# Cross-attention with a routed expert network on one core: register waits at the end, a new order for the last token tile's routing, rows read by fours, idle products

## The chip, the cores and the metric

The kernel runs on one core of one Trainium2 chip, which is trn2. The metric is the device time of one execution in microseconds (us); what counts is the median of several runs. The profile is of one execution. TensorE, VectorE, ScalarE and GpSimd compute; SyncE only issues DMAs here. In the rows of the profile these engines are called PE, DVE, ACT, POOL and SP; "PEld" is TensorE's loading of weights, and a "q" behind an engine's name is its instruction queue (sequencer).

## The reference

```
x = x + xattn(layernorm(x), ctx_512)        # 16 x 64 tokens of 256, 16 heads
x = x + ffn(layernorm(x))

def ffn(x):                                 # 16 experts, the best 4 per token
    logits = x @ router_w.T + expert_bias
    scores = softmax(logits)
    top_w, top_idx = top_k(scores, 4)
    top_w = top_w / sum(top_w)
    act = silu(x @ gate_proj) * (x @ up_proj)     # per expert, 256 -> 224
    out = act @ down_proj                         # per expert, 224 -> 256
    return sum(out[top_idx] * top_w)
```

Everything is float32. The attention's weights are multiplied into each other first, so that a step needs only one projection in front and one behind.

## The kernel before

The 1024 tokens are T = 8 token tiles of 128. Attention runs as eight steps, one per token tile. Each step of TensorE does the scores (`score`, L1065), the transposes of the normalised scores (`transposed`, L1075), the products with the context (`attend`, L1088), and `project` (L1102, eight products of 128x256) for the token tile of the step before. Between them stand `route` (L1113), `logits` (L1123) and `ranks` (L1133, L1134) of the token tile two steps back. An argument t or i counts token tiles from 0, so the last ones are T - 2 = 6 and T - 1 = 7. The routing of one token tile goes through several engines:

- `residual` on VectorE (from L703) adds the projection to x and starts the second layer norm; `rstd2` on GpSimd (L364) takes the inverse root; `norm2` (L720) writes the normalised rows and signals `l2_done`.
- `route` transposes them, `xt2` on ScalarE copies them, `logits` multiplies with the router's weights (`lg_done`).
- `router` on VectorE (from L729) finds the four best experts and their one-hot matrix MT (`mt_done`); `top` on GpSimd (L373) takes the powers for the softmax, and `weights` (VectorE, ending at L763) makes the weights from them.
- `ranks` counts, per expert, the tokens ahead; `tally` (VectorE, L782 to L791) makes from it PLACE, the four rows of each token in the HBM tensor `rows`, and advances RUN, the count per expert (`rk_read`).
- `place` on GpSimd (L385) writes the normalised token with its weights to these four rows, one indirect DMA each (`sent`).

The experts run over "expert tiles" of 128 rows of `rows`, all of one expert. The first PH = 8 of them (0 to 7) are the first 128 rows of experts 0 to 7 and need no table. From tile 8 on the first row and the expert come from a table that is made when the last token tile is tallied: `tiles_of_experts` (from L865) and `first_rows_of_tiles` (to L894) on VectorE, `tables` on TensorE (L1177 to L1180), and `tables` on VectorE, which copies the results to TABR (first rows, L900), TAB (experts, L901) and MASK (L904). `tab_ready` reaches 4 with the copy at L901. There are 39 tiles in this run; "used" is this number, read from the table.

One expert tile is: `load` on SyncE (L295), `turn` (L1194, transposes), `gate_up` (L1205), `turn_act` (L1218) and `down` (L1229) on TensorE; `rows_t`, `index`, `silu` (L583) and `act_t` on ScalarE; `weight` (L828), `product` (L837) and `weigh` (L847) on VectorE; `add` on GpSimd (L415), an accumulating indirect DMA into `out` for even tiles and into a second tensor `odd` for odd ones (`added`). TensorE is software-pipelined: in one turn it does `turn(k+1)`, `gate_up(k)`, `turn_act(k-1)`, `down(k-2)`; for the first eight tiles `fore(k)` is the first half of this and `aft(k)` the second.

The order on each engine is the order of the code; there is no scheduler. Engines meet in semaphores only. Tiles 8 to 31 run in a loop of three groups of UN = 8 (on TensorE at L1288), and the rest, 32 to 38 here, in a part with a branch per tile (L1290). At the start of each group TensorE loads the ten expert numbers that the group needs into registers, with one instruction of line 231:

```
def steps(q, ks):
    e = experts(mybir.EngineType.PE, UN * q + ks[0] - BEHIND, len(ks) + BEHIND)
    for k in ks:
        turn(q, k + 1)
        gate_up(q, k, e[k - ks[0] + BEHIND])
        turn_act(q, k - 1)
        down(q, k - BEHIND, e[k - ks[0]])
```

In the part with branches `steps(q, (k,))` is called per tile and loads three. SyncE loads first rows in the same way (line 224), eight at a time in the loop. `scattered(T)` on SyncE waits until all writes of `place` have landed.

At the end SyncE reads `odd` (L330) and ScalarE reads `out` (L632), each in four chunks of 256 KB, VectorE adds them (L953), and both engines store. Before the reads each engine waits for the last odd or even add. How many there are depends on "used", and is found by a list of 24 compare-and-branch pairs, one for each possible number (L324 and L629).

## Time and profile before

| | us |
|---|---|
| median of three runs | 271.15 (269.78 to 271.21) |
| the profiled execution | 269.85 |
| its span, first to last instruction | 268.0 |
| TensorE busy | 231.3 (86%) |
| ScalarE busy | 127.4 (48%) |
| VectorE busy | 117.5 (44%) |
| GpSimd busy | 113.3 (42%) |

The span falls into five stages: loads and the multiplied weights to about 30 us; attention to about 129; the first eight expert tiles with the last token tile's routing between them to about 155; the other expert tiles to about 246; the last adds and the sum of the two halves to 268. A group in the profile is named by line, engine and operation; a wait is put down to the instruction that released it. The granted clock is that of TensorE, where 1.00 is 2.4 GHz and 0.50 is 1.2 GHz. "Issue" is time in which nothing shown was waited for.

### The profile page before, as it was taken

How to read it: one execution, taken by the hardware profiler on the slowest of the kernel's cores; microseconds unless marked ns; L12 is line 12 of the kernel's file. 1: busy time of each engine (PE TensorE's matmuls, PEld its weight loads, DVE VectorE, ACT ScalarE, POOL GpSimd, SP SyncE). 2: the span in 40 equal slices, each digit the busy share in tenths (PEclk: the TensorE clock that was granted, in tenths of full speed). 3: DMA queues.
4: the chain of work that ended last, by engine and by line, in shares of the span. 5: the costliest groups of instructions: out<-in, count | busy, mean ns of one | idle time of the engine just before them, and what ended most of it. 6: DMA issues, size and time to landing. Idle time of an engine off the chain costs nothing.

```text
span 268.0 us, 6658 instructions
## 1 busy us (share of the span) xinstructions
PE 231.3 (86%) x2010; PEld 171.9 (64%) x2011; DVE 117.5 (44%) x415; ACT 127.4 (48%) x497; POOL 113.3 (42%) x101
## 2 busy tenths in 40 slices
PE   8769979999999999959799789989999999999000
PEld 6768857888888788845566456656665666666000
DVE  0453461455767658581676322323332332333004
ACT  1517276796867868692243234433443443443000
POOL 2151000011834627255287645554644655645500
PEclk9979999999999999995999999999999999999855
DMA  7999999999822113045122695544543554244477
GB/s 252 370 414 409 288 359 440 403 227 235 308 80 75 63 44 107 22 144 175 36 79 93 83 219 103 102 68 78 99 76 66 89 85 60 34 44 56 45 216 259
DMA packets 22367, 42.92 MB, mean 160 GB/s; under 512 B 3664, under 2 KB 17104, under 8 KB 21840
## 3 DMA queue, kind: packets, MB, share of 16 engines
q1 hardware_dynamic: 13456, 29.75, 35.1%
q0 software_dynamic: 7152, 8.68, 18.6%
q10 hardware_dynamic: 1728, 4.10, 4.2%
q8 instruction: 16, 0.26, 0.4%
q14 instruction: 15, 0.12, 0.2%
HBM read 28.33 MB, written 15.11 MB: 162 GB/s over the span
## 4 chain that ended last, share of the span: by engine, by line
PE 67%; DMA 11%; ACT 7%; DVE 6%; issue 4%; SPq 3%; POOL 1%; ACTq 1%; POOLq 0%; DVEq 0%
PE bank L1205 20%; PE bank L1229 11%; PE bank L1047 11%; ACT WORK L501 5%; DMA STAGE<-wq 5%; PE bank L1088 3%; PE bank L1065 3%; PE bank L1075 3%; PE bank L1194 3%; PE bank L1102 3%; PE bank L1218 3%; DMA out<-WORK,IDX 3%; PE bank L991 2%; DMA M<-out 2%; PE bank L1024 1%
## 5 line engine op out<-in xcount | busy, mean ns | idle before, releaser
L1205 PE MATMUL bank<-WGU,XNT 128*128 (+1 forms) x156 | 65.2, 541 | 0.0
L385 POOL DMA_INDIRECT rows<-XE,PLACE x32 | 31.8, 993 | 35.2 <-DVE PLACE L791 27.7
L415 POOL DMA_INDIRECT out<-WORK,IDX x20 | 31.2, 1560 | 28.4 <-ACT IDX L563 20.8
L1229 PE MATMUL bank<-STAGE,CA 112*128 (+1 forms) x156 | 40.0, 380 | 0.0
L501 ACT ACTIVATE WORK<-bank,NM 128x64 f32<-128x64 f32 x128 | 38.0, 349 | 3.5 <-DVE NM L680 3.4
L415 POOL DMA_INDIRECT odd<-WORK,IDX x19 | 29.5, 1555 | 19.2 <-ACT IDX L563 9.2
L1205 PEld LDWEIGHTS bank<-WGU,XNT 128*128 128x128 f32 x156 | 26.5, 190 | 14.5 <-issue 14.5
L437 ACT ACTIVATE XNT<-bank 128x256 f32<-128x256 f32 (+1 forms) x44 | 17.7, 403 | 34.3 <-PE bank L1194 34.2
L837 DVE TENSOR_TENSOR WORK<-WORK,bank 128x224 f32<-128x224 f32 x39 | 15.1, 387 | 41.4 <-ACT WORK L583 41.2
L1102 PE MATMUL bank<-N,WORK 128*128 128x256 f32 x128 | 32.8, 403 | 0.4 <-ACT WORK L437 0.4
L583 ACT ACTIVATE WORK<-bank 128x224 f32<-128x224 f32 x39 | 13.9, 357 | 37.2 <-PE bank L1205 37.2
L501 ACT ACTIVATION_READ_ACCUMULATOR WORK<-bank,NM 128x1 f32 x128 | 31.1, 243 | 0.0
L1047 PE MATMUL bank<-XNT,M 128*128 128x128 f32 x256 | 31.1, 276 | 0.0
L1047 PEld LDWEIGHTS bank<-XNT,M 128*128 128x128 f32 x256 | 29.8, 192 | 0.1
L1229 PEld LDWEIGHTS bank<-STAGE,CA 112*128 112x128 f32 x156 | 26.5, 190 | 2.3
L1102 PEld LDWEIGHTS bank<-N,WORK 128*128 128x128 f32 x128 | 23.9, 197 | 4.6 <-ACT WORK L437 1.0
L847 DVE TENSOR_SCALAR WORK<-bank,WC 128x256 f32<-128x256 f32 x39 | 18.9, 483 | 13.9 <-PE bank L1229 13.5
L437 ACT ACTIVATE WORK<-bank 128x512 f32<-128x512 f32 x32 | 18.9, 615 | 5.8 <-PE bank L1088 5.4
L1218 PEld LDWEIGHTS bank<-CN,WORK 128*112 128x112 f32 x78 | 10.2, 134 | 15.3 <-issue 14.8
L364 POOL TENSOR_TENSOR RSTD<-VE,MH 128x1 f32<-128x1 f32 x8 | 4.8, 603 | 35.3 <-DVE VE L709 35.3
L1194 PE MATMUL bank<-CN,XNF 128*128 128x128 f32 x80 | 15.9, 280 | 4.1 <-DMA XNF<-rows 2.9
L680 DVE TENSOR_REDUCE NM<-bank 128x8 f32<-128x512 f32 x16 | 10.3, 686 | 20.0 <-PE bank L1065 20.0
(128 smaller groups left out, 298.5 us busy)
## 6 DMA issues: line engine op xcount, KB each, us to landing
WGU<-wgu SPq DMA_DIRECT2D x1, 7168.0 KB, 29.0
XNF<-rows SPq DMA_DIRECT2D x40, 136.5 KB, 2.3
STAGE<-wd SPq DMA_DIRECT2D x1, 3584.0 KB, 35.5
rows<-PADR SPq DMA_DIRECT2D x1, 2184.0 KB, 24.1
STAGE<-wq SPq DMA_DIRECT2D x4, 512.0 KB, 15.5
STAGE<-woT SPq DMA_DIRECT2D x2, 1024.0 KB, 20.5
WORK<-kcqT_a SPq DMA_DIRECT2D x2, 512.0 KB, 9.2
X<-x ACTq DMA_DIRECT2D x2, 512.0 KB, 9.2
```

The source lines that it names most:

```text
L385: gp.indirect_dma_start(out=rows, out_offset=bass.IndirectOffsetOnAxis(ap=PLACE[:, t % XB, k:k + 1], axis=0), in_=XE[:, t % XB, :], in_off ...
L415: gp.indirect_dma_start(out=out if j % 2 == 0 else odd, out_offset=bass.IndirectOffsetOnAxis(ap=IDX[:, j % UN:j % UN + 1], axis=0), in_=YW ...
L437: return act.activation(dst, src, ACT.Copy)
L501: act.activation(PR[:, b, to, :], bank[2 + b][:, q * L:(q + 1) * L], ACT.Exp, bias=NM[:, b, q:q + 1], accum_out=SM[:, b, to:to + 1]).then_ ...
L837: dve.tensor_tensor(AC[:, j % 2, :], SG[:, j % 2, :], bank[2 + j % 2][:, F:2 * F], ALU.mult).then_inc(act_done, 1)
L847: dve.tensor_scalar(YW[:, j % UN, :], bank[4 + j % 2][:, 0:D], WC[:, j % UN:j % UN + 1], None, ALU.mult).then_inc(scaled, 1)
L1047: last = pe.matmul(bank[g][:, q * P:(q + 1) * P], M[:, c, h:h + 2, :].rearrange("p h d -> p (h d)"), XNT[:, c, bass.ts(t, P)], start=(c == ...
L1102: m = pe.matmul(bank[6][:, 0:D], CT[:, q, :], N[:, q, :], start=(q == 0), stop=(q == NP - 1))
L1194: last = pe.transpose(bank[0][:, c * P:(c + 1) * P], XG[:, j % UN, c * P:(c + 1) * P], IDN)
L1205: last = pe.matmul(bank[2 + j % 2][:, 0:2 * F], XGT[:, j % 2, c, :], WGU[:, bass.ds(e, 1), c, :].rearrange("p a f -> p (a f)"), start=(c = ...
L1218: last = pe.transpose(bank[1][0:FH, c * P:(c + 1) * P], AC[:, j % 2, c * FH:(c + 1) * FH], IDN)
L1229: last = pe.matmul(bank[4 + j % 2][:, 0:D], ACT_T[:, j % 2, c, :], WD[:, bass.ds(e, 1), c, :].rearrange("p a f -> p (a f)"), start=(c == 0 ...
```

## The change

Six edits are in the diff:

1. **Register waits.** ScalarE and SyncE compute the number of even or odd adds times 16 from "used" (`adds`) into a register, and wait for the semaphore against it. The lists of compares are gone.
2. **Rows by fours.** SyncE loads four first rows and issues tiles 8 to 11, then five more and issues tiles 12 to 16; only then it loads "used" and enters its loop, one group later.
3. **The routing of token tiles 6 and 7.** TensorE does ranks(6) ahead of fore(0), in another PSUM bank (1 instead of 6) and without the wait for x1_done; route(7) comes behind fore(1), logits(7) behind aft(1), ranks(7) behind aft(2). GpSimd does three of the four writes of place(6) ahead of top(7), instead of two. ScalarE does silu(0, 1) and the rows of tile 2 ahead of xt2(7).
4. **VectorE in the same stretch.** All eight `weight` copies go first; tally(6) comes ahead of residual(7); product(0, 0) stands between residual(7) and norm2(7); two `weigh` stand ahead of `tiles_of_experts`; `tables` comes right behind weigh(0, 2), ahead of product(0, 5) and weigh(0, 3).
5. **Idle products.** In the last attention step TensorE does four products of zeros between the two `transposed` and two ahead of `attend`, into bank 0, where nobody reads them.
6. **TensorE's loop** calls `steps` per tile, so that it loads three expert numbers per tile instead of ten per group.

```diff
+        def adds(used, a):
+            return (((used & (P - 1)) + (1 - a)) >> 1) * 16
...
             sp.wait_ge(tab_ready, 4)
+            row = first_rows(mybir.EngineType.SP, PH, UN // 2)
+            scattered(T)
+            for j in range(UN // 2):
+                load(PH // UN, j, row[j])
+            row = first_rows(mybir.EngineType.SP, PH + UN // 2, UN // 2 + 1)
+            for j in range(UN // 2, UN + 1):
+                load(PH // UN, j, row[j - UN // 2])
             used = tiles_used(mybir.EngineType.SP)
-            row = first_rows(mybir.EngineType.SP, PH, 1)[0]
-            scattered(T)
-            load(PH // UN, 0, row)
-            with sp.Fori(PH // UN, SURE) as q:
+            with sp.Fori(PH // UN + 1, SURE) as q:
                 steps(q, range(UN))
...
-            closed(1)
+            sp.wait_ge(added[1], sp.to_reg(adds(used, 1)))
...
-            place(T - 2, range(0, TOPK // 2))
+            place(T - 2, range(0, TOPK - 1))
             top(T - 1)
-            place(T - 2, range(TOPK // 2, TOPK))
+            place(T - 2, range(TOPK - 1, TOPK))
...
             steps(0, (0,))
+            rows_t(0, 2)
+            index(0, 2)
+            silu(0, 1)
             xt2(T - 1)
-            for k in range(1, PH - 1):
+            act_t(0, 0)
+            for k in range(2, PH - 1):
...
-            for n in range(UN * SURE, NT + 1):
-                with act.If(used == n):
-                    act.wait_ge(added[0], nth_add(0, n - 1 - (n - 1) % 2))
+            act.wait_ge(added[0], act.to_reg(adds(used, 0)))
...
-            for k in range(3):
+            for k in range(PH):
                 weight(0, k, k)
             router(T - 2)
             weights(T - 2)
+            tally(T - 2)
             residual(T - 1)
+            product(0, 0)
             norm2(T - 1)
-            tally(T - 2)
-            product(0, 0)
+            product(0, 1)
             router(T - 1)
-            product(0, 1)
+            product(0, 2)
             tally(T - 1)
             weights(T - 1)
-            weight(0, 3, 3)
-            product(0, 2)
+            product(0, 3)
             weigh(0, 0)
+            weigh(0, 1)
             tiles_of_experts()
-            weight(0, 4, 4)
-            product(0, 3)
-            weigh(0, 1)
+            product(0, 4)
             first_rows_of_tiles()
-            weight(0, 5, 5)
-            product(0, 4)
             weigh(0, 2)
-            weight(0, 6, 6)
+            tables()
             product(0, 5)
             weigh(0, 3)
-            tables()
-            weight(0, 7, 7)
             product(0, 6)
...
-                pe.matmul(bank[6][:, D + P:D + P + E], TRI[:, :], MT[:, :], start=True, stop=True)
+                at = bank[1 if t == T - 2 else 6]
+                pe.matmul(at[:, D + P:D + P + E], TRI[:, :], MT[:, :], start=True, stop=True)
...
+            def idle(n):
+                for _ in range(n):
+                    pe.matmul(bank[0][:, 0:D], ZERO[:, 0:P], ZERO[:, :], start=True, stop=True)
...
                 transposed(i, 0)
+                if i == T - 1:
+                    idle(4)
...
                 ranks(i - 2)
+                if i == T - 1:
+                    idle(2)
                 attend(i)
...
             for q in range(3, NP):
                 project(T - 1, q)
+            ranks(T - 2)
             fore(0)
+            fore(1)
+            route(T - 1)
+            aft(1)
+            logits(T - 1)
+            fore(2)
+            aft(2)
             pe.wait_ge(x1_done, T)
-            ranks(T - 2)
-            route(T - 1)
-            fore(1)
-            logits(T - 1)
-            aft(1)
-            fore(2)
             ranks(T - 1)
-            aft(2)
             fore(3)
...
             with pe.Fori(PH // UN, SURE) as q:
-                steps(q, range(UN))
+                for k in range(UN):
+                    steps(q, (k,))
```

The instructions as each engine has them show three of the places. First TensorE, from the last five projections of token tile 7 on; L1133 and L1134 are `ranks`, L1113 is `route`, L1123 `logits`. Before:

```order
L1102 MATMUL bank<-N,WORK 128x256 x5
L1194 MATMUL bank<-CN,XNF 128x128 x2
L1205 MATMUL bank<-WGU,XNT 128x448 x2
L1133 MATMUL bank<-MT,TRI 128x16
L1134 MATMUL bank<-MT,ONES 128x16
L1113 MATMUL bank<-CN,XE 128x128 x2
L1194 MATMUL bank<-CN,XNF 128x128 x2
L1205 MATMUL bank<-WGU,XNT 128x448 x2
L1123 MATMUL bank<-RW,XN2C 128x16 x2
L1218 MATMUL bank<-CN,WORK 112x128 x2
L1194 MATMUL bank<-CN,XNF 128x128 x2
```

In the changed kernel (`turn` is L1203 there, `gate_up` L1214, `turn_act` L1229, `route` L1112, `logits` L1122):

```order
L1101 MATMUL bank<-N,WORK 128x256 x5
L1133 MATMUL bank<-MT,TRI 128x16
L1134 MATMUL bank<-MT,ONES 128x16
L1203 MATMUL bank<-CN,XNF 128x128 x2
L1214 MATMUL bank<-WGU,XNT 128x448 x2
L1203 MATMUL bank<-CN,XNF 128x128 x2
L1214 MATMUL bank<-WGU,XNT 128x448 x2
L1112 MATMUL bank<-CN,XE 128x128 x2
L1229 MATMUL bank<-CN,WORK 112x128 x2
L1122 MATMUL bank<-RW,XN2C 128x16 x2
L1203 MATMUL bank<-CN,XNF 128x128 x2
L1214 MATMUL bank<-WGU,XNT 128x448 x2
```

ranks(6) is now ahead of the first gate_up, route(7) behind the second instead of the first, and logits(7) directly behind one turn_act.

Second VectorE, around the copies of the table. COPY is `weight`, TENSOR_TENSOR on WORK and a bank is `product`, TENSOR_SCALAR on WORK is `weigh`. Before:

```order
L894 TENSOR_TENSOR BACK<-NEXT,FROM 128x128
L828 COPY WC<-XNF 128x1
L837 TENSOR_TENSOR WORK<-WORK,bank 128x224
L847 TENSOR_SCALAR WORK<-bank,WC 128x256
L828 COPY WC<-XNF 128x1
L837 TENSOR_TENSOR WORK<-WORK,bank 128x224
L847 TENSOR_SCALAR WORK<-bank,WC 128x256
L900 CAST TABR<-bank 1x128
L901 CAST TAB<-bank 1x119
L904 TENSOR_SCALAR MASK<-bank,CN 128x128
L828 COPY WC<-XNF 128x1
```

In the changed kernel:

```order
L898 TENSOR_TENSOR BACK<-NEXT,FROM 128x128
L851 TENSOR_SCALAR WORK<-bank,WC 128x256
L904 CAST TABR<-bank 1x128
L905 CAST TAB<-bank 1x119
L908 TENSOR_SCALAR MASK<-bank,CN 128x128
L841 TENSOR_TENSOR WORK<-WORK,bank 128x224
L851 TENSOR_SCALAR WORK<-bank,WC 128x256
```

Between the end of the table's making (BACK) and its copy (TABR) stood two products, two weighs and two copies; now one weigh stands there.

Third SyncE, from the store of token tile 7 on; L224 loads first rows, L231 loads "used". Before:

```order
L280 DMA out<-X 128x256
L231 TENSOR_LOAD TAB
L224 TENSOR_LOAD TABR
L295 ISA
L295 DMA XNF<-rows 128x273
L314 UNCONDITIONAL_BRANCH
L314 ISA
L224 TENSOR_LOAD TABR
L292 REGISTER_ALU
L295 ISA
L295 DMA XNF<-rows 128x273
```

In the changed kernel:

```order
L284 DMA out<-X 128x256
L224 TENSOR_LOAD TABR
L299 ISA
L299 DMA XNF<-rows 128x273
L299 ISA
L299 DMA XNF<-rows 128x273
L299 ISA
L299 DMA XNF<-rows 128x273
L299 ISA
L299 DMA XNF<-rows 128x273
L224 TENSOR_LOAD TABR
L299 ISA
```

Four DMAs (tiles 8 to 11) now follow the first load of registers; before there was one, and the second came behind the loop's load.

## Rows read from the trace of the kernel before

**Rows 1.** Chain of waits at the loop's ends: start us, us, engine, tile, line, count
```profile
176.69 1.50 PE bank L1205 x4
...
180.43 1.55 PE bank L1205 x4
...
200.15 1.50 PE bank L1205 x4
...
203.65 1.55 PE bank L1205 x4
```

**Rows 2.** Timeline of TensorE: start, us, engine, line, operation, count, [idle before <-releaser]
```profile
118.89 0.66 PE L1075 MATMUL bank<-CN,WORK 128*128 128x128 f32 x4 [1.71 <-DVE WORK L690]
...
120.41 1.98 PE L1088 MATMUL bank<-WORK,KR 64*64 64x512 f32 x8 [0.83 <-ACT WORK L437]
...
123.59 2.91 PE L1102 MATMUL bank<-N,WORK 128*128 128x256 f32 x6 [0.16 <-ACT WORK L437]
...
128.95 0.38 PE L1194 MATMUL bank<-CN,XNF 128*128 128x128 f32 x2
...
132.54 0.44 PE L1113 MATMUL bank<-CN,XE 128*128 128x128 f32 x2 [1.67 <-DVE XE L720]
...
152.28 0.44 PE L1194 MATMUL bank<-CN,XNF 128*128 128x128 f32 x2 [1.65 <-DMA XNF<-rows]
...
156.52 0.43 PE L1194 MATMUL bank<-CN,XNF 128*128 128x128 f32 x2 [1.21 <-DMA XNF<-rows]
...
225.80 0.38 PE L1194 MATMUL bank<-CN,XNF 128*128 128x128 f32 x2
```

**Rows 3.** Stretches: length, busy us (count) per engine, granted clock, DMA share, GB/s
```profile
119.60:126.20 6.60, 5.63 (x18) 3.17 (x19) 1.57 (x10) 2.46 (x8) 3.42 (x4) 0.50 0.67 203
134.00:150.00 16.00, 15.92 (x74) 10.22 (x73) 10.69 (x53) 6.16 (x22) 12.12 (x11) 1.00 0.32 84
```

**Rows 4.** Chain of waits at the end, ScalarE's queue
```profile
255.41 0.04 ACTq L629
...
258.21 0.35 ACTq L632
```

**Rows 5.** Chain of waits in an undisturbed attention step
```profile
68.19 2.69 PE bank L1102 x12
```

**Rows 6.** Timeline of VectorE and GpSimd between attention and tile 8
```profile
125.73 0.96 POOL L385 DMA_INDIRECT rows<-XE,PLACE  x1 [0.30 <-issue]
...
127.76 1.04 POOL L373 TENSOR_TENSOR X<-NAT,D 128x4 f32<-128x4 f32 x1 [1.07 <-issue]
...
129.92 0.41 DVE L703 TENSOR_TENSOR X<-bank,X 128x256 f32<-128x256 f32 x1
...
132.94 0.22 DVE L791 TENSOR_REDUCE PLACE<-OR 128x4 int32<-128x64 f32 x1
...
133.98 1.04 POOL L385 DMA_INDIRECT rows<-XE,PLACE  x1 [2.01 <-DVE PLACE L791]
...
139.84 0.28 DVE L865 TENSOR_TENSOR CMP<-RUN,CN 128x128 f32<-128x128 f32 x1
...
143.73 0.29 DVE L894 TENSOR_TENSOR BACK<-NEXT,FROM 128x128 f32<-128x128 f32 x1
...
148.26 0.27 DVE L900 CAST TABR<-bank 1x128 int32<-1x128 f32 x1
```

**Rows 7.** TensorE's register loads, line 231: count, ns min/median/max, first and last start
```profile
L231 PEldq TENSOR_LOAD <-TAB x2: 494/1614/2733, 152.8 to 153.5; - x2
...
L231 PEldq TENSOR_LOAD <-TAB x2: 769/776/782, 224.1 to 226.7; - x2
```

**Rows 8.** DMA issues near 118 us and at 144.01: KB, us to landing
```profile
XNF<-rows SPq DMA_DIRECT2D x3, 136.5 KB, 2.2
...
rows<-XE,PLACE POOLq DMA_INDIRECT x1, 3.5
```

**Rows 9.** Line 415, the adds, over the whole span
```profile
DMA to landing us min/median/max: 3.3/3.8/4.9
```

More of the change, by code:

```diff
@@ L320, in _ @@
                             steps(q, (k,))
-            def closed(a):
-                for n in range(UN * SURE, NT + 1):
-                    with sp.If(used == n):
-                        last = n - 1 - (n - 1 - a) % 2
-                        sp.wait_ge(added[a], nth_add(0, last))
-            closed(1)
+            sp.wait_ge(added[1], sp.to_reg(adds(used, 1)))
             for c in range(CH):
@@ L626, in _ @@
                             tail(q, k)
-            for n in range(UN * SURE, NT + 1):
-                with act.If(used == n):
-                    act.wait_ge(added[0], nth_add(0, n - 1 - (n - 1) % 2))
+            act.wait_ge(added[0], act.to_reg(adds(used, 0)))
             for c in range(CH):
@@ L781, in tally @@
                 dve.wait_ge(rk_done, t + 1)
-                dve.tensor_tensor(RK[:, :], bank[6][:, D + P:D + P + E], RUN[:, :], ALU.add).then_inc(rk, 1)
+                at = bank[1 if t == T - 2 else 6]
+                dve.tensor_tensor(RK[:, :], at[:, D + P:D + P + E], RUN[:, :], ALU.add).then_inc(rk, 1)
                 dve.wait_ge(rk, 2 * t + 1)
-                dve.tensor_tensor(RUN[:, :], bank[6][:, D + P + E:D + P + 2 * E], RUN[:, :], ALU.add).then_inc(rk_read, 1)
+                dve.tensor_tensor(RUN[:, :], at[:, D + P + E:D + P + 2 * E], RUN[:, :], ALU.add).then_inc(rk_read, 1)
                 dve.tensor_tensor(OR[:, :, :], OH[:, :, :], RK[:, :].unsqueeze(1).to_broadcast([P, TOPK, E]),
@@ L1216, in turn_act @@
                     pe.wait_ge(at_evac, g)
+                else:
+                    pe.wait_ge(rk_read, T - 1)
                 for c in range(2):
```

3 lines of the change are left out of this document (2 added, 1 removed).

## The prediction

> **What bounds the kernel now.** I read the granted clock by stretches first, then TensorE's timeline for every place where it sits idle, then VectorE's and GpSimd's for what it waited for there, and last the end of the chain of waits. From tile 9 on TensorE sets the pace, an even 2.82 us per tile from 180.43 to 200.15 [rows 1]. So what can be had lies in three other places.
>
> The hand-over from attention to experts. In the last attention step TensorE waits 1.71 us for the normalised scores and then 0.83 us for ScalarE [rows 2]. Behind that the granted clock is 0.50, the lower level of 1.2 GHz, from 119.6 to 126.2 us [rows 3]: attend(7) takes 1.98 us, and the eight projections run from 123.59 to 128.95. Then TensorE waits 1.67 us for the normalised last token tile (l2_done), 1.65 us for the rows of tile 8 and 1.21 us before tile 9 [rows 2]. Tile 8 is the first whose place comes out of the routing table. The chain to it is l2_done, logits, ranks, tally, table, TABR, a load of row numbers, a DMA.
>
> The loop over full groups of eight: the first gate_up of a group starts 3.74 and 3.50 us after the last one of the group before [rows 1].
>
> The end: the last add has landed when ScalarE's compares begin at 255.41, and its first read of the sums is issued at 258.21 [rows 4].
>
> **The change part by part. Idle products.** One pass of a 128x256 product at full clock is 2.69/12 = 0.224 us [rows 5], and a product has two. idle(4) is 1.79 us in a gap of 1.71, idle(2) 0.90 us in a gap of 0.83. The second transposes come 0.1 late, which ScalarE hides, since it copies their result only when its table load is over; attend(7) starts about 0.2 late. If the clock stays at 2.4 GHz, attend takes 1.0 instead of 1.98, and projections with logits 16 x 0.224 + 0.4 (an estimate for four short passes) = 4.0 instead of 128.95 - 123.59 = 5.4. TensorE is through at 128.95 + 0.2 - 1.0 - 1.4 = 126.75. From below: if zeros don't hold the clock, the 0.2 is lost and nothing comes back. I take the gain, since a shortage of products is all that stands ahead of the fall in the rows.
>
> **The new order up to l2_done.** Little of that 2.2 us gets through, since the last token tile hangs on GpSimd. place(5) holds it until 125.73 + 0.96 = 126.69, and top(6) starts 1.07 later because the logits were late [rows 6]; now it starts at once. Behind it come weights(6) and, new here, tally(6) ahead of residual(7): four operations of about 0.2 like the one in [rows 6], 0.8. residual(7) starts at 129.92 - 1.06 + 0.8 = 129.65, and l2_done comes 0.2 to 0.3 earlier, at about 132.3. TensorE meanwhile does ranks(6), gate_up(0) and now gate_up(1). It is idle from about 130.45: a wait of 1.9 instead of 1.67, with a whole turn and gate_up (1.7 us) more behind it. The eight weight() copies now ahead of router(6) wait for the load of tile 7; if that lands after logits(6) near 124.6, GpSimd covers up to 1.3 us of it, being held until 126.69 anyway.
>
> **From there to the table.** logits(7) no longer stands behind gate_up(1), but ranks(7) stands behind gate_up(2) and down(0), so its result is only some 0.2 earlier, as is weights(7). The table begins at 139.84 before [rows 6]; now weigh(1), which waits for down(1), and product(3) stand ahead of it: about 140.4. It takes the same 4.2 us (139.84 to 143.73 + 0.29, a product and a weigh included), 4.2 - 0.5 now that weigh(2) stands behind it: 144.2. TensorE's tables() follow gate_up(5) and end at 145.2. Before, TABR queued behind weigh(3) until 148.26; now it comes at about 144.9, and the last part that SyncE waits for at 145.3, **3.4 earlier** than 148.7. Queued behind tables() on VectorE is product(5): it ends at 146.1, and TensorE wants it at about 148.
>
> **Rows by fours.** SyncE loads four row numbers in place of "used" and one. From 0.78 us for three and 2.73 for ten on TensorE [rows 7], four are about 1.0: 146.3. But now scattered(T) ends last. place(7) needs weights(7), done at about 139.0; a write starts 0.8 after VectorE's result (132.94 + 0.22 to 133.98) and the next ones 1.26 apart (0.96 and 0.30) [rows 6]: the fourth at 139.8 + 3.8 = 143.6. The fourth landed after 3.5 [rows 8]: 147.1. The load of tile 8 goes out near 147.5, lands 2.2 later [rows 8], and turn(8) starts at 149.75 instead of 152.28: -2.5. TensorE would be free at 149.1, so 0.6 of the wait stays. The loads of tiles 9 to 11 follow back to back, without a second table load between. TensorE itself loads "used" and ten expert numbers at the loop's entry, from 153.5 for 2.73 us until 156.2; the turn of tile 9 follows at 156.52 [rows 2, 7]. With three per tile this is over before tile 8's products are. Tile 9 starts at 149.75 + 3.05 = 152.8: **-3.7** in all up to here.
>
> **Three loads per tile in the loop.** Each tile now has a load of 0.78 us. The last seven tiles already run so: one load begins at 224.1, TensorE's next turn at 225.80, and that row has no idle time [rows 2, 7]. The sequencer leads the engine by 1.7 us there, so the load is covered with 0.9 to spare. At the two loop ends the excess goes: (3.74 - 2.82) + (3.50 - 2.82) = **-1.6**.
>
> The Trainium skill (DMA: Bandwidth & Descriptors, "Latency and other measured facts") gives a tensor_load a floor of about 600 ns, which speaks against splitting one load into eight. "used" alone took 494 ns in this trace [rows 7], so the row is under it. By that floor, seven more loads in each of three groups are 21 x 0.6 = 12.6 us of the sequencer's time, an estimate.
>
> **Register waits.** ScalarE's compares after the landing go: 255.41 to 258.21, 2.80 us [rows 4]. SyncE has the same list behind the odd adds, so its reads of odd start as much earlier and are nearly over when ScalarE's begin. Bounds: if the reads of out no longer share with those of odd, the last chunk gains 3.6 instead of 2.8; if the reads of odd stretch the last add, whose like landed after 3.3 to 4.9 us [rows 9], up to 1.2 is lost, which leaves 1.6. I take **-3.0**, nearest to the compares.
>
> The Trainium skill (Advanced Engine Details and Errata, "Control Flow Timing") puts a compare-and-branch at about 108 ns. Of 17 compares that makes 1.8 us, an estimate; the rows show 2.8.
>
> **Sum.** 3.7 + 1.6 + 3.0 = 8.3 us. The profiled execution took 269.85 us (span 268.0): 261.55. The median of the runs is 271.15: 262.85. Which of the two the next runs resemble can't be seen, so I take the middle, **262.2 us**.
>
> **The rivals.** *The clock falls again* (0.22). The new wait for l2_done is 1.9 us, longer than the 1.71 that went ahead of the fall, and short products follow it. Against it: behind the wait of 1.67 at this place the clock stayed at 1.00 [rows 3]. That the zeros don't hold the clock belongs here too. Price: the low stretch of 6.6 us cost 1.0 + 1.4 = 2.4; another costs from 0 to half of 6.6, 3.3. With 2.4: 264.6.
>
> *The gaps at the loop's ends are not the loads* (0.08) but the way back to the loop's start. Against it: the load at the entry ends 0.3 us before the turn behind it. Then 1.6 stays, and 1.2 at the entry: 265.0. The Trainium skill (Runtime: NRT & Kernel Launch, "Instruction fetch mechanics") says that a taken branch out of the fetched pages stalls a sequencer; that would be such a gap, and no row here separates it.
>
> *The register waits bring nothing* (0.05): a wait on a register costs what the compares did. The compares are gone, so it takes 2.8 us from elsewhere: 262.2 + 3.0 = 265.2.
>
> *Slower: the loads are not covered in the loop* (0.03). Place: before the turn of each of the 24 tiles in full groups. With no lead of the sequencer each would pay 0.78 and 0.3 until the turn, 1.1 us, 26 in all: 288. It comes out slower than before from 8.3/24 = 0.35 us per tile, that is, when the lead falls from 1.7 to 0.75 us. Against it stand the seven dynamic tiles, which have branches between them besides.
>
> **How the numbers follow.** Forecast 0.60, the rivals on the faster side 0.35, several shortfalls at once 0.02, slower 0.03. The range takes in the bounds at the end (3.6 and 1.6 for 3.0), the 0.65 to either base, tile 8 from 0.6 earlier (no wait left) to 1 later, and the clock and the loop: 259.0 to 265.8. Half a per cent is 1.4 us, about what a measurement of this kernel can tell from no change: faster 0.95, within it 0.02, slower 0.03.
>
> **What would show it.** A clock of 1.00 from 116 to 132; projections over near 126.7; a wait of about 1.9 for l2_done with gate_up(1) ahead of it; TABR near 145; turn(8) near 149.8 with under 1 us of wait, and tile 9 three later; 2.82 across both loop ends; ScalarE's first read within 0.2 of the last add's landing. Wrong would be: a clock of 0.50 behind 130; the rows of place(7) landing after 148; idle time before turns inside the loop; a last add that lands after more than 4 us.

## The result and the profile after

The changed kernel took 263.75 us in the median of four runs (261.37 to 266.97), beside 271.18 us for the kernel before in the same group: a ratio of 0.970 [0.961, 0.978]. The forecast was 262.2 (259.0 to 265.8). The execution whose trace follows took 266.97 us (span 265.1), the longest of the four; the ratios here and below leave out such executions, more than 1.5% above the fastest of their kernel, while the medians hold them. Line numbers have moved: `turn` is L1203, `gate_up` L1214, `down` L1240, the idle products L1139, the reads of `odd` and `out` L331 and L635.

TensorE's clock by stretches (columns as in [rows 3]):

```profile
119.60:126.20 6.60, 5.98 (x37) 4.21 (x35) 3.42 (x22) 2.54 (x8) 3.37 (x4) 1.00 0.71 209
126.20:132.20 6.00, 4.33 (x18) 2.28 (x16) 3.83 (x19) 1.55 (x6) 2.43 (x4) 1.00 0.18 60
133.20:139.60 6.40, 6.38 (x16) 4.15 (x17) 1.87 (x9) 1.46 (x5) 4.06 (x4) 0.50 0.24 87
140.00:150.00 10.00, 10.00 (x46) 6.45 (x45) 8.35 (x37) 3.79 (x14) 5.79 (x6) 1.00 0.17 58
```

The stretch that ran at 0.50 before [rows 3] now runs at 1.00, 2.4 GHz. But now the clock is at 1.2 GHz through all 6.4 us of the stretch from 133.2. TensorE's timeline of the same kernel (columns as in [rows 2]) shows what it did around it:

```profile
118.95 0.66 PE L1074 MATMUL bank<-CN,WORK 128*128 128x128 f32 x4
...
119.50 1.11 PE L1139 MATMUL bank<-ZERO 128*128 128x256 f32 x4
120.54 1.09 PE L1087 MATMUL bank<-WORK,KR 64*64 64x512 f32 x8
...
124.59 2.40 PE L1101 MATMUL bank<-N,WORK 128*128 128x256 f32 x10
...
132.31 0.44 PE L1112 MATMUL bank<-CN,XE 128*128 128x128 f32 x2 [1.78 <-DVE XE L723]
...
134.56 3.19 PE L1214 MATMUL bank<-WGU,XNT 128*128 128x448 f32 x4
...
139.68 0.22 PE L1133 MATMUL bank<-MT,TRI 128*128 128x16 f16 x1
...
154.64 0.44 PE L1203 MATMUL bank<-CN,XNF 128*128 128x128 f32 x2 [2.45 <-DMA XNF<-rows]
...
157.51 0.39 PE L1203 MATMUL bank<-CN,XNF 128*128 128x128 f32 x2
```

The zeros have closed the gaps of 1.71 and 0.83 us of [rows 2]; attend(7) takes 1.09 instead of 1.98, and the projections are over near 126.8. Then TensorE waits 1.78 us for l2_done; behind that gate_up(2) takes 3.19 us, and ranks(7) comes at 139.68. The turn of tile 8 waits 2.45 us and starts at 154.64, later than the 152.28 of before.

What stands between, from the timelines of GpSimd and VectorE (columns as in [rows 6]):

```profile
126.78 1.04 POOL L374 TENSOR_TENSOR X<-NAT,D 128x4 f32<-128x4 f32 x1
...
129.68 0.41 DVE L706 TENSOR_TENSOR X<-bank,X 128x256 f32<-128x256 f32 x1
...
143.25 0.28 DVE L869 TENSOR_TENSOR CMP<-RUN,CN 128x128 f32<-128x128 f32 x1
...
146.73 0.96 POOL L386 DMA_INDIRECT rows<-XE,PLACE  x1 [0.31 <-issue]
...
147.92 0.28 DVE L904 CAST TABR<-bank 1x128 int32<-1x128 f32 x1 [0.47 <-PE bank L1187]
```

And three landings: the last write of place(7), issued at 146.73; the first two loads of rows behind the table, from 151.17; the last three adds (two into `out`, one into `odd`).

```profile
DMA to landing us min/median/max: 4.2/4.2/4.2
...
DMA to landing us min/median/max: 3.4/3.4/3.5
...
DMA to landing us min/median/max: 3.6/3.8/5.3
```

SyncE's first load of rows waits for the last write (146.73 + 4.2), not for TABR. The register loads answer to [rows 7]: count, ns min/median/max, first and last start, first TensorE's loads from the loop's entry on, most of them of three registers, then SyncE's of first rows (the first, of four registers, took 519):

```profile
L231 PEldq TENSOR_LOAD <-TAB x33: 488/784/1065, 155.1 to 243.1; - x33
...
L224 SPq TENSOR_LOAD <-TABR x11: 270/277/1716, 148.4 to 218.4; - x11
```

The chain of waits answers to [rows 1] and [rows 4]:

```profile
177.56 1.51 PE bank L1214 x4
180.37 1.51 PE bank L1214 x4
...
200.05 1.51 PE bank L1214 x4
202.86 1.51 PE bank L1214 x4
...
250.96 5.28 DMA out<-WORK,IDX
256.25 0.34 ACTq L635
...
257.59 4.09 DMA M<-out
```

Both loop ends now take 2.81 us, the pace of any tile, where 3.74 and 3.50 stood. ScalarE's first read goes out at 256.25, straight behind the landing. But that landing took 5.28 us. In the chain of before it took 3.68, and the last read 5.01:

```profile
251.72 3.68 DMA out<-WORK,IDX
...
259.55 5.01 DMA M<-out
```

**Where the time went.** The traces reach the last attention step up to 3.8 us apart (the last section follows two of them there). So every trace is read from the first transposes of the last attention step on, called the mark here, ahead of which the kernels are the same. Each number below is a difference of two starts in TensorE's timeline (those transposes, route(7), the turns of tiles 8 and 9), of the start of the last add, and of the span; "clock" is the granted clock from 133 to 140.

| kernel | to route(7) | to turn(8) | turn(8) to turn(9) | to the last add | to the end | clock |
|---|---|---|---|---|---|---|
| before | 16.02 | 35.76 | 4.24 | 95.20 | 16.28 | 1.00 |
| the change, first trace | 15.73 | 38.06 | 2.87 | 93.45 | 14.14 | 0.51 |
| the change, second | 15.73 | 35.18 | 2.87 | 93.42 | 15.23 | 0.76 |
| the change, third | 15.72 | 34.73 | 2.87 | 93.47 | 14.07 | 0.76 |
| fill_l2 | 15.74 | 33.38 | 2.86 | 93.33 | 14.39 | 1.00 |
| hold_adds | 15.70 | 32.73 | 2.86 | 93.91 | 14.63 | 1.00 |
| fill_hold, first | 15.70 | 32.46 | 2.86 | 93.74 | 14.54 | 1.00 |
| fill_hold, second | 15.69 | 32.27 | 2.86 | 93.84 | 14.48 | 1.00 |
| regs_only | 16.07 | 35.85 | 4.32 | 95.32 | 14.44 | 1.00 |
| late_odd | 15.73 | 33.69 | 2.86 | 93.38 | 18.01 | 1.00 |
| group_loads | 15.71 | 35.01 | 4.09 | 95.36 | 14.57 | 0.76 |
| no_idle | 15.72 | 34.61 | 4.52 | 93.52 | 14.62 | 1.00 |
| idle_only | 14.97 | 36.35 | 4.09 | 95.16 | 16.34 | 0.91 |
| old_rows | 15.72 | 33.32 | 3.00 | 93.53 | 14.23 | 1.00 |

In all three of its traces the change gains 1.37 us between turn(8) and turn(9) and about 1.75 in the loop behind it; at turn(8) it loses 2.30 or gains 0.58 or 1.03; at the end it gains 2.14, 1.05 and 2.21. From the mark to the end (the columns from "to turn(8)" to "to the end" added up) it is 151.5 us before and 148.5, 146.7 and 145.1 in the three traces of the change: 3.0, 4.8 and 6.3 us gained.

What the fall of the clock costs can be read ahead of the transfers that tile 8 waits for, at the start of ranks(7) in TensorE's timeline. It stands 19.91 to 19.96 us from the mark in the seven traces with the new order in which the clock stayed up; 21.62 to 21.65 in the three with 0.76 in the last column; 23.10 in the one with 0.51. So the fall costs 1.7 or 3.1 us there. The kernel before has 20.35, so with the clock up the new order is 0.4 ahead at this place.

### The profile page after: what moved, and what is told of

It reads as the page before. It is cut to its first block, busy times and chain, and to the rows that moved or that the text cites. A ratio compares the mean times of both kernels' runs of the same rounds, so it can differ in the third digit from the quotient of the medians.

```text
span 265.1 us, 6670 instructions
## 1 busy us (share of the span) xinstructions
PE 233.8 (88%) x2022; PEld 174.6 (66%) x2023; DVE 117.8 (44%) x415; ACT 127.6 (48%) x497; POOL 113.7 (43%) x101
## 4 chain that ended last, share of the span: by engine, by line
PE 66%; DMA 15%; DVE 4%; issue 4%; ACT 4%; POOL 2%; SPq 2%; ACTq 0%; POOLq 0%; DVEq 0%
PE bank L1214 19%; PE bank L1240 11%; PE bank L1046 11%; DMA STAGE<-wq 6%; ACT WORK L502 4%; DMA out<-WORK,IDX 3%; PE bank L1064 3%; PE bank L1101 3%; PE bank L1074 3%; PE bank L1203 3%; PE bank L1229 3%; PE bank L1087 3%; DMA rows<-XE,PLACE 3%; DMA XNF<-rows 2%; PE bank L990 2%
## 5 line engine op out<-in xcount | busy, mean ns | idle before, releaser
L1214 PE MATMUL bank<-WGU,XNT 128*128 (+1 forms) x156 | 66.6, 550 | 0.0
L386 POOL DMA_INDIRECT rows<-XE,PLACE x32 | 32.1, 1003 | 37.9 <-DVE PLACE L795 25.7
L1240 PE MATMUL bank<-STAGE,CA 112*128 (+1 forms) x156 | 40.9, 386 | 0.0
L1214 PEld LDWEIGHTS bank<-WGU,XNT 128*128 128x128 f32 x156 | 27.1, 194 | 14.9 <-issue 14.9
L1101 PE MATMUL bank<-N,WORK 128*128 128x256 f32 x128 | 31.5, 390 | 0.9 <-ACT WORK L438 0.9
L1240 PEld LDWEIGHTS bank<-STAGE,CA 112*128 112x128 f32 x156 | 27.0, 193 | 2.4 <-issue 0.2
L1101 PEld LDWEIGHTS bank<-N,WORK 128*128 128x128 f32 x128 | 23.1, 190 | 4.7 <-ACT WORK L438 1.3
L1229 PEld LDWEIGHTS bank<-CN,WORK 128*112 128x112 f32 x78 | 10.4, 136 | 16.1 <-issue 15.9
L438 ACT ACTIVATE CA<-bank 112x256 f32<-112x256 f32 (+1 forms) x43 | 16.3, 379 | 4.4 <-PE bank L966 2.7
```

Source lines behind the costliest of these rows:

```text
L386: gp.indirect_dma_start(out=rows, out_offset=bass.IndirectOffsetOnAxis(ap=PLACE[:, t % XB, k:k + 1], axis=0), in_=XE[:, t % XB, :], in_off ...
L438: return act.activation(dst, src, ACT.Copy)
L1101: m = pe.matmul(bank[6][:, 0:D], CT[:, q, :], N[:, q, :], start=(q == 0), stop=(q == NP - 1))
L1214: last = pe.matmul(bank[2 + j % 2][:, 0:2 * F], XGT[:, j % 2, c, :], WGU[:, bass.ds(e, 1), c, :].rearrange("p a f -> p (a f)"), start=(c = ...
L1229: last = pe.transpose(bank[1][0:FH, c * P:(c + 1) * P], AC[:, j % 2, c * FH:(c + 1) * FH], IDN)
L1240: last = pe.matmul(bank[4 + j % 2][:, 0:D], ACT_T[:, j % 2, c, :], WD[:, bass.ds(e, 1), c, :].rearrange("p a f -> p (a f)"), start=(c == 0 ...
```

## The experiments

They ran in three groups. The changed kernel, run again with the first and the last, had 263.37 us (ratio 0.974 [0.970, 0.978]) and 264.06 (0.977 [0.972, 0.982]); the kernel before 270.70, 270.01 and 270.25.

The first of these repeats was to tell the clock from the transfers: if the transfers alone were to blame, tile 8 would start behind 153 whether the clock fell or not. It fell (0.76 from 133 to 140), and tile 8 started at 151.18 instead of 154.64, so that rival is out.

Of the last of these repeats was expected:

> The changed kernel as it is, as the measure for the other three of this group. Theory: 263.5, between the two medians it has had (263.75 and 263.37), with a fall of the clock behind the wait for l2_done of 2 to 7 us in length, and the last add landing after 4.8 to 5.4 us. Rival: no fall in this execution; then the turn of tile 9 starts before 153.5.

Measured: the fall is there (0.76 from 133 to 140), the last add landed after 4.78 us, and the turn of tile 9 starts at 154.26, as the theory had it; the median is 0.6 higher than it said.

**fill_l2: does the wait for l2_done bring the clock down?** Four more products of zeros, into a bank that is free:

```diff
             fore(1)
+            idle(4, 5)
             route(T - 1)
```

> Four more products of zeros, into bank 5, between gate_up of tile 1 and route(7), where TensorE waits 1.8 us for l2_done. Theory 1: the clock stays at 1.00 from 116 us to the end of the experts, ranks(7) ends near 136.9 instead of 139.9, TABR is copied 3 us earlier, and the median falls by 1.5 to 3 us, to 261 to 262. The four products are 1.8 us, so that route(7) may come up to 0.1 late. Rival (the DMAs set tile 8): the clock stays, the table comes 3 us earlier, and tile 8 still starts at 153 or later, with a longer wait of TensorE; the time moves by less than 0.5.

Measured: 262.64 us, ratio 0.973 [0.968, 0.977]. In the trace the wait is gone and the clock holds, here by the stretch from 133 to 140:

```profile
133.00:140.00 7.00, 6.74 (x35) 4.55 (x34) 4.03 (x21) 2.87 (x10) 4.48 (x6) 1.00 0.22 81
```

The same stretch of the changed kernel's second trace:

```profile
133.00:140.00 7.00, 7.00 (x27) 4.22 (x27) 3.42 (x18) 2.02 (x8) 3.70 (x4) 0.76 0.20 76
```

route(7) comes at the same place in both (15.74, 15.73), and turn(8) 1.80 us earlier with the filled wait. The time was expected to fall by 1.5 to 3 us; the median is 0.7 lower, and the ratios (0.973 and 0.974) show no difference. How often the clock falls may be why: of the eight traces of kernels with the new order and the wait open, four show the fall (the change three times, group_loads), four do not (hold_adds, late_odd, old_rows, no_idle), all with the same wait of 1.76 to 1.84 us. Of the three with the wait filled none does. In all fourteen traces, every fall between 25 and 240 us stands behind a wait of TensorE of 1.7 to 2.2 us. That fits a wait that lets the clock fall in some executions and not in others; that the zeros prevent it is not shown by three traces, when four of eight without them have no fall either.

**hold_adds: are the adds what makes the rows land late?** GpSimd starts its first add only when all writes of `place` have landed:

```diff
             place(T - 1)
+            for k in range(XB):
+                gp.wait_ge(sent[k], 16 * TOPK * len(range(k, T, XB)))
```

> GpSimd waits for the landing of all token writes before its first add, so that no add is in flight beside the last token writes and, for some 2 us longer, beside the rows of tile 8. Theory (the adds stretch them): the fourth write of the last token tile lands 2.6 us after its issue, as the three ahead of it do, instead of 4.2, and tile 8's rows land in about 2.2 instead of 3.4; tile 8 starts up to 2.4 us earlier where TensorE waits for it, 1 to 2 us in the median. Rival (the fourth write is last in its queue and its landing is so long by itself): it lands after 4 us as before, the adds start later by as much, and nothing is gained; the adds would then be caught up with by tile 16.

Measured: 262.49 us, 0.974 [0.969, 0.978]. The last write of place(7) landed after 3.55 us though no add ran beside it: it is long without them, and the forecast's 3.5 [rows 8] holds (3.1 to 4.5 over the traces in which the chain of waits shows it). But the rows of tile 8 landed after 2.0 us in place of the 2.6 to 3.4 of the changed kernel, with the same three loads behind them, so it is these that the adds stretch. From the chain of waits:

```profile
143.16 3.55 DMA rows<-XE,PLACE
...
146.94 2.02 DMA XNF<-rows
```

In this trace the clock did not fall either, so 32.73 is to be held against the 33.38 of fill_l2: 0.65 gained. The adds that were held back then cost 0.4 to 0.5 in the next stretch (93.91 against 93.42 to 93.47). Of the 1 to 2 us expected in the median, 0.9 is there, and the ratio is that of the changed kernel (0.974): in time, nothing is shown.

**fill_hold: both together.**

> Both edits together: the products of zeros in the wait for l2_done, and no add before the token writes have landed. If the two causes are independent, the clock stays at 1.00, the fourth write lands after 2.6 us, tile 8 is there when TensorE is (about 149.5), and the whole is 260 to 261 us. If the landing is long by itself, the time equals that of the products alone.

Measured: 261.67 us, 0.969 [0.965, 0.973]. Once more beside the changed kernel, in the third group:

> The changed kernel with four more products of zeros ahead of route(7) and the first add behind the last write of place(7), once more beside the changed kernel. Theory: the clock stays at 1.00 from 116 to the last tile, the rows of tile 8 land after 2.1 to 2.2 us, and the median is 1.5 to 2 below that of the changed kernel: 261.7, with a spread of under 1.5 us. Rival: the difference of the first comparison was chance; both have 263 then.

Measured: 262.28 us, 0.970 [0.965, 0.974]. Against the changed kernel the median is lower by 1.7 and 1.8 us in the two groups, and no version here is faster, though old_rows, below, has the same ratio in the second group. The 260 to 261 us expected were missed; the last write of place(7) landed after 3.15 us, where 2.6 were expected. The spread in the second group was wider than expected (261.65 to 264.62). TensorE's timeline of the first:

```profile
130.09 1.89 PE L1141 MATMUL bank<-ZERO 128*128 128x256 f32 x8
132.00 0.44 PE L1114 MATMUL bank<-CN,XE 128*128 128x128 f32 x2
...
148.76 0.44 PE L1205 MATMUL bank<-CN,XNF 128*128 128x128 f32 x2
```

Neither route(7) nor the turn of tile 8 has idle time before it. From route(7) to the last tile TensorE's timeline shows one more wait, 0.26 us ahead of logits(7).

**regs_only: the register waits alone**, on the kernel before:

```diff
-            closed(1)
+            sp.wait_ge(added[1], sp.to_reg(adds(used, 1)))
...
-            for n in range(UN * SURE, NT + 1):
-                with act.If(used == n):
-                    act.wait_ge(added[0], nth_add(0, n - 1 - (n - 1) % 2))
+            act.wait_ge(added[0], act.to_reg(adds(used, 0)))
```

> The kernel before with the register waits alone (edit 1). Theory: the compares go, and SyncE's reads of odd, which now start as soon as the last odd add has landed, stretch the last even add, as in the changed kernel, where it landed after 5.28 us instead of 3.68. So ScalarE's first read follows the landing within 0.1 us, the last add lands after about 5, and the end comes 2.1 us nearer to the last add's issue (14.1 instead of 16.3): 271.2 - 2.1 = 269.1. Rival 1: the long landing belongs to the new order of the routing or to chance; then the last add lands after 3.7 here and the whole 2.8 to 3.0 is had: 268.3. Rival 2: a wait on a register costs what the compares did: 271.2. The clock of the last attention step and the loop's ends stay as before.

Measured: 268.77 us beside 270.01, 0.994 [0.989, 0.998], 1.2 us lower by the medians and 1.6 by the ratio. The chain at the end:

```profile
252.26 5.37 DMA out<-WORK,IDX
...
257.65 0.34 ACTq L627
...
259.00 4.36 DMA M<-out
```

The read follows the landing at once, and the add lands after 5.37 as in the changed kernel: the long landing comes with the register waits and not with the new order. From the last add's start to the end it is 14.44 instead of 16.28.

**late_odd: is it the reads of odd that stretch the last add, and is that bad?** SyncE waits for the even adds too:

```diff
             sp.wait_ge(added[1], sp.to_reg(adds(used, 1)))
+            sp.wait_ge(added[0], sp.to_reg(adds(used, 0)))
```

> The changed kernel, but SyncE waits for the last even add too before it reads odd. Theory: the reads of odd are what stretches the last add; without them beside it it lands after 3.7 instead of about 5.3, ScalarE's reads start 1.5 us earlier, but they then share the DMA engines with all of odd. From the last add's issue to the end: 16.28 of before less the 2.80 of compares gives 13.5, against 14.14 in the changed kernel: 263.4 - 0.6 = 262.8. Rival 1: what the add gains the reads lose, since the same bytes pass the same engines: 263.4, with a landing of 3.7. Rival 2: the add is slow by itself there (its rows, not its neighbours): it lands after 5 as before, and odd's reads come later: 264.5 or more.

Measured: 267.06 us, 0.986 [0.982, 0.990], 3.7 us above the 263.37 of the first group (3.3 by the ratios). The chain:

```profile
245.39 3.90 DMA out<-WORK,IDX
...
249.31 0.37 ACTq L636
...
250.68 9.36 DMA M<-out
```

The first half of the theory holds: alone, the add lands after 3.90. The second half failed, and of the rivals only the second has the time, for another reason than it gave: ScalarE's last read now takes 9.36 us, with all eight reads issued between 249.3 and 251.0. The stretched add costs 1.1 to 1.6 us, and with that cost in it the early start of `odd` is still ahead by 2.8 to 3.9: from the add's start to the end it takes 18.01 us here, 14.07 to 15.23 in the changed kernel.

**group_loads: edit 6 undone.**

```diff
-                for k in range(UN):
-                    steps(q, (k,))
+                steps(q, range(UN))
```

> The changed kernel with TensorE's loop loading ten expert numbers per group again (edit 6 undone). Theory: the gaps at the loop's ends are the loads. Then the first gate_up of a group starts 3.7 and 3.5 us after the last one of the group before (2.81 with single loads), 1.6 to 1.8 us in all, and at the entry the load of ten, which TensorE's sequencer can only begin once turn(8) is sent off, holds the turn of tile 9 for another 0.9 to 1.2: 263.4 + 2.5 to 3.0 = 265.9 to 266.4. Rival 1: the gaps are the way back to the loop's start and went by something else in the change; then 2.81 stays across the ends and the time is 263.4. Rival 2: only the loop's ends count, as the entry hides behind the wait for the rows of tile 8: 265.1.

Measured: 265.93 us, 0.983 [0.976, 0.990]. The chain at the loop's ends, and the turn of tile 9 in TensorE's timeline:

```profile
175.47 1.50 PE bank L1214 x4
179.29 1.55 PE bank L1214 x4
...
199.01 1.51 PE bank L1214 x4
202.53 1.55 PE bank L1214 x4
```

```profile
155.27 0.43 PE L1203 MATMUL bank<-CN,XNF 128*128 128x128 f32 x2 [1.07 <-issue]
```

The gaps are back, 3.82 and 3.52 us, and the turn of tile 9 waits 1.07 us for nothing but the sequencer. Entry and loop together are 4.09 - 2.87 + 95.36 - 93.45 = 3.1 us of this trace; by the ratios it is 1.7 to 2.5. The rival that the gaps are the way back to the loop's start has fallen, since the loop is the same and only the loads differ. The stall that the Trainium skill (Runtime: NRT & Kernel Launch, "Instruction fetch mechanics") gives for a taken branch out of the fetched pages would be a gap in either kernel; with single loads the trace shows 2.81 us across the ends as anywhere, so it adds nothing to the time there.

**no_idle and idle_only: edit 5 undone, and alone.**

```diff
                 transposed(i, 0)
-                if i == T - 1:
-                    idle(4)
...
-                if i == T - 1:
-                    idle(2)
                 attend(i)
```

> The changed kernel without the six idle products (edit 5). Theory: the clock falls to 0.50 at about 119.5 as before; attend(7) takes 2.0 us and the projections end near 129 instead of 126.8. Top(6) on GpSimd then waits for the logits again (127.8 instead of 126.8), so that about 1.0 of the 2.2 us comes through to l2_done. TensorE then waits at l2_done for under 1 us, and if the length of that wait is what makes the clock fall there, the second fall is gone, which gives 0.7 to 1.5 back: 263.4 + 1.0 - 0.7 to 1.5 = 262.9 to 263.7, with a clock of 1.00 behind 130. Rival 1: all 2.2 us come through and the clock still falls at l2_done: 265.6. Rival 2: the zeros do nothing to the clock; it stays at 1.00 through 119.5 to 126 without them, and the time is 0.2 less than with them.

Measured: 265.72 us (263.45 to 267.09), 0.982 [0.973, 0.991]. The clock by stretches:

```profile
119.60:126.20 6.60, 5.15 (x33) 3.69 (x31) 3.59 (x23) 2.57 (x8) 3.32 (x4) 1.00 0.72 212
133.00:140.00 7.00, 6.75 (x34) 4.68 (x34) 4.43 (x21) 2.80 (x11) 4.47 (x6) 1.00 0.22 80
151.50:156.00 4.50, 4.50 (x14) 2.73 (x13) 0.39 (x2) 1.31 (x4) 2.77 (x2) 0.62 1.01 228
```

This is as the second rival had it for the trace: without the zeros the clock stayed at 1.00 from 119.6 to 126.2, in this execution, and route(7) came as early as with them (15.72). The gaps were open (1.70 and 0.83 us). So an open gap does not always bring the clock down: of the three traces with the gaps open two fall there (before, regs_only), of the eleven with the zeros none. Here it fell in the stretch from 151.5 instead, behind a wait of 2.23 us for the rows of tile 8. The runs lie higher than those of the changed kernel, by 0.5 to 0.8% in the ratio, but the intervals overlap, and how much of it is the zeros can't be read off.

The same six products on the kernel before:

> The kernel before with the idle products alone (edit 5). Theory: the clock stays at 1.00 from 119.5 to 126, attend(7) takes 1.1 instead of 2.0 us and the projections end at about 126.9 instead of 129; GpSimd's top(6), held until 126.7, starts about 1.0 earlier, so l2_done comes 1.0 earlier, and TensorE waits there for 2.5 to 3 us instead of 1.67. Behind a wait as long as that the clock can fall, which costs back 0 to 1.5: 270.7 - 1.0 + 0 to 1.5 = 269.7 to 271.2. Rival 1: all 2.2 us come through to the end: 268.5. Rival 2: the zeros don't hold the clock, 0.50 shows from 119.7 on, and the time is that of before or 0.2 more.

Measured: 270.64 us beside 270.25, 1.001 [0.998, 1.004], no difference that can be measured. The clock by stretches:

```profile
119.00:126.00 7.00, 6.38 (x37) 4.56 (x37) 2.99 (x18) 2.50 (x8) 3.79 (x4) 1.00 0.73 209
131.40:135.00 3.60, 3.60 (x13) 2.17 (x12) 0.44 (x2) 1.09 (x4) 2.00 (x2) 0.60 0.10 39
```

It went as the theory had it: route(7) came 1.05 us earlier (14.97 against 16.02), then the clock fell behind a wait of 1.94 us (0.69 of the longer wait that was expected now came ahead of ranks(6)), and turn(8) stands 0.6 later than before.

**old_rows: edit 2 undone.** SyncE loads "used" and one row, then eight rows in its loop:

```diff
-            row = first_rows(mybir.EngineType.SP, PH, UN // 2)
+            row = first_rows(mybir.EngineType.SP, PH, 1)[0]
             scattered(T)
-            for j in range(UN // 2):
-                load(PH // UN, j, row[j])
...
+            load(PH // UN, 0, row)
...
-            with sp.Fori(PH // UN + 1, SURE) as q:
+            with sp.Fori(PH // UN, SURE) as q:
```

> The changed kernel with SyncE reading rows in the old way (edit 2 undone): used and one row, tile 8, then eight rows in the loop. Theory: tile 8 hangs on the last write of place(7) and not on the registers, so the turn of tile 8 stays within 0.3 us of the changed kernel; the rows of tile 9 go out behind a load of eight registers, some 1.6 us after those of tile 8, and land 1.6 us after them or later, where TensorE wants them 2.9 us behind the turn of tile 8, so they are still in time: 263.4 with 0 to 0.5 on top. Rival 1: the rows of tiles 9 and 10 then land too late, with idle time before the turns of both: 1 to 2 us more, 264.4 to 265.4. Rival 2: three loads fewer beside it make tile 8's rows land after 2.2 instead of 3.0 us, and the kernel is 0.8 faster: 262.6.

Measured: 262.37 us, 0.970 [0.965, 0.974], beside 0.977 [0.972, 0.982] for the changed kernel in the same group. The rows of tile 8 landed after 2.3 us, in the changed kernel's trace beside it after 2.6; the turn of tile 9 has no wait:

```profile
150.94 0.44 PE L1199 MATMUL bank<-CN,XNF 128*128 128x128 f32 x2 [0.94 <-DMA XNF<-rows]
...
153.94 0.43 PE L1199 MATMUL bank<-CN,XNF 128*128 128x128 f32 x2
```

So the second rival is the nearest: with an add in flight, three loads close behind stretch the first one by 0.4 (in the two other traces of the change by 0.7 and 1.2), and all that the fours save is 0.13 at turn(9) (2.87 against 3.00). Edit 2 brings nothing here and may cost some tenths. The medians are 1.7 apart, but the clock did not fall in this trace and fell in the other, and the shares can't be told apart.

## Why the forecast was right, and where it was not

262.2 was forecast and 263.75 measured, faster and within the range. By its steps:

- **Idle products and the way to l2_done: right.** Clock 1.00 from 116 to 132, projections over at 126.8 (forecast 126.75), route(7) at 132.31 (132.3), wait 1.78 (1.9). The remark that little of the 2.2 us gets through was right as well: 0.29 at route(7). The reason given for the zeros holds only in part: a shortage of products stood ahead of the fall, but in no_idle the same shortage brought none, and alone the zeros gain nothing that can be measured (idle_only).
- **The clock stays up behind l2_done: wrong.** The forecast gave this 0.78 and leaned on one trace of before, in which the clock stayed at 1.00 behind a wait of 1.67 [rows 3]. The rival with 0.22 came true in all three traces of the changed kernel. Its price of 2.4 lies between the 1.7 and the 3.1 us that the fall costs at ranks(7). Held against the 33.69 us of late_odd, the same code up to there with the clock up, turn(8) is 1.0, 1.5 and 4.4 us later (the last with 0.9 of a longer landing of the write in it). One execution was taken for a rule.
- **Table and place(7): right.** In late_odd the last write starts 26.92 us from the mark, the forecast put it at 143.6 - 116.52 = 27.08; it landed after 3.3 there. SyncE waits for this write and not for the table, as said. A load of four registers took 0.52 us and not 1.0, which changes nothing behind a later write. The floor of about 600 ns for a `tensor_load` (the Trainium skill, DMA: Bandwidth & Descriptors, "Latency and other measured facts") differs from the rows: SyncE's median is 277 ns, of single registers.
- **The rows of tile 8: mis-sized.** 2.2 us was taken from loads near 118 us [rows 8], the first of eight that SyncE issues back to back from 118.0 to 121.7: they had other loads of rows behind them, but no add beside them. In the change three loads and an add go with it, and it is 2.6 to 3.4; it is 2.0 to 2.2 with the loads and no add (hold_adds, fill_hold), and 2.1 to 2.3 with adds and no load close behind (before, regs_only, idle_only, old_rows). The Trainium skill (DMA: Bandwidth & Descriptors, "Latency and other measured facts") has the access to HBM dominate a DMA's fixed cost and grow with the load on it; these landings agree in the direction, though no run tells the memory from the DMA engines that the transfers share. Without the clock's fall turn(8) gains 2.1 to 2.4 (late_odd, fill_l2 and old_rows against 35.76), where 2.5 was forecast; in no_idle it gains 1.15, as the last write landed after 4.5. old_rows lacks edit 2, and the zeros alone lose 0.6, the fall of the clock included (idle_only). So this gain is put down to edits 3 and 4, which no run undoes by themselves.
- **Turn of tile 9 and the loop: right.** 2.87 us behind turn(8) (3.05 forecast), so 1.37 gained there; 95.20 to 93.45, 1.75, for 1.6; 2.81 across both ends. group_loads gives it all back. The loads of three registers in the loop took 0.78 in the median and showed no idle time before a turn: the slower rival has fallen too.
- **Register waits: right in kind, mis-sized.** -3.0 was taken for the compares; it is -1.84 alone (regs_only) and -2.14, -1.05 and -2.21 in the change. The compares went whole, and the first read follows the landing by 0.02 us. But the bound that was given the least weight, the add stretched by the reads of odd, came in full and beyond: 4.8 to 5.3 us against 3.68, so 1.1 to 1.6 for the "up to 1.2". That the reads of odd would be nearly over when ScalarE's begin was too much: in two of the traces the last of them lands 1.6 and 2.1 us behind ScalarE's first issue, 2.9 before. The smaller overlap gives some of it back: ScalarE's last read lands after 4.09 and 4.52 us in two of the traces (5.54 in the third) instead of 5.01.

Of the signs that the prediction named for being wrong, three are in the first trace: a clock of 0.50 behind 130, the last write of place(7) landing at 150.95 and not by 148, and a last add of 5.28 us.

By the medians the change gained 7.4 us where the steps add up to 8.3; the other 0.65 of the 1.55 us between forecast and result is the base: the middle of 269.85 and 271.15 was taken, and the kernel before came out at 271.18. By the traces the steps fell further short: 3.0, 4.8 and 6.3 us were gained. The end accounts for 0.8 to 0.9 of what is missing in two traces and almost 2 in one; the clock and the transfers ahead of tile 8, which differ from execution to execution, for most of the rest. Why the medians lie further apart than the traces is open; the one trace of the kernel before is of a fast execution (269.85 us), and nothing shows where the slower ones lose their time. So that the forecast came within 1.55 us is in part luck: turn(8) was 1.5 to 4.8 us later than forecast in every trace of the change. The result lies between the forecast of 262.2 and the first rival's 264.6. A clock that falls in some executions and not in others would give that, but it fell in all three that were traced, and what it did in the others is not known.

## What to carry to other kernels

Close one wait of TensorE, and look at the next one behind it: here the fall of the clock moved from the attention step to l2_done, and once it stood behind the wait for the rows of tile 8. Filling the next wait and keeping the adds out of the way brought 1.7 to 1.8 us in the median; of either alone no gain is shown. Read a clock from more than one execution before a forecast leans on it. Price a DMA by a row that had the same neighbours in flight, not by the shortest row of its kind. And where a transfer is stretched by another one that starts early, compare the ends: the overlap that made the last add 1.1 to 1.6 us longer brought 2.8 to 3.9 more than it cost.

## What was not expected of the hardware

**The same stretch, different clocks.** With the same instructions behind l2_done and the same wait of 1.76 to 1.84 us ahead, the granted clock fell to 0.50 in four traces and stayed at 1.00 in four.

**Executions differ at the start, hardly behind it.** The same kernel, fill_hold, took 261.74 and 264.62 us in its two traced executions. The first transposes of the last attention step, in the first and in the second (TensorE's timelines):

```profile
116.30 0.66 PE L1076 MATMUL bank<-CN,WORK 128*128 128x128 f32 x4 [0.18 <-DVE WORK L695]
```

```profile
119.25 0.66 PE L1076 MATMUL bank<-CN,WORK 128*128 128x128 f32 x4 [0.18 <-DVE WORK L695]
```

They stand 2.95 us apart, and so does a copy of VectorE in the first attention step already (35.74 and 38.70). From the mark to the end it is 259.9 - 116.30 = 143.60 and 262.7 - 119.25 = 143.45. The initial loads are not what parts them: the second set of products on line 979, which waits for one of these loads, starts at 17.17 in the first and 16.97 in the second. Then, from 16.0 to 22.8 us, the granted clock is 1.00 in the first and 0.50 in the second, and the fourth set of transposes on line 1003 starts at 25.13 and 27.52. So 2.4 of the 2.95 us are there by then, with the clock. The first execution has a fall too (0.71 from 10 to 15), but behind it TensorE waits 2.46 us for that load in any case.
